# The last batch of a sandwich-norm transformer layer: up products two chunks ahead, low halves on VectorE, and norms that wait for the root alone

**Profiler page.** One profiled execution on the slowest core, in us unless ns is written; L12 is line 12 of the kernel. 1 busy time (PEld: TensorE's weight loads), 2 busy tenths in 40 slices (PEclk: granted clock), 3 DMA queues, 4 the chain that ended last, 5 costly groups with the idle time before them and its releaser, 6 DMA issues.

```text
span 474.3 us, 8011 instructions
## 1 busy us (share of the span) xinstructions
PE 413.7 (87%) x2910; PEld 342.5 (72%) x2910; DVE 288.1 (61%) x927; ACT 223.1 (47%) x341; POOL 187.5 (40%) x313
## 2 busy tenths in 40 slices
PE   5675896899899998999999989998899989758992
PEld 4464865458699985577899965587899865537991
DVE  7547987458747678358478676487476771451114
ACT  5425458763433248834342368634232478232321
POOL 7627712743513226617122256335122265032232
PEclk9886777999999999999999999999999999979996
DMA  8647000100687000202873002004960002000001
GB/s 233 232 152 160 0 1 2 45 1 1 175 227 176 1 1 19 72 1 84 213 204 78 2 0 90 1 1 150 253 133 2 1 1 90 2 0 0 1 1 44
DMA packets 32264, 33.81 MB, mean 71 GB/s; under 512 B 1889, under 2 KB 31329, under 8 KB 32225
## 3 DMA queue, kind: packets, MB, share of 16 engines
q1 hardware_dynamic: 32224, 33.30, 25.5%
HBM read 20.19 MB, written 13.11 MB: 70 GB/s over the span
## 4 chain that ended last, share of the span: by engine, by line
PE 64%; DVE 9%; POOL 8%; DMA 7%; ACT 6%; issue 3%; SPq 1%; POOLq 0%; DVEq 0%; ACTq 0%
PE ps L310 33%; PE ps L507 9%; PE ps L495 7%; PE ps L523 7%; DMA q_t<-qk_scratch 6%; DMA qk_scratch<-qk_s 2%; POOL hid_s L945 2%; ACT probs L771 2%; POOL rstd_z L918 1%; PE ps L597 1%; PE ps L557 1%; SPq L337 1%; PE ps L460 1%; DVE masked_scores L1104 1%; PE ps L566 1%
## 5 line engine op out<-in xcount | busy, mean ns | idle before, releaser
L1104 DVE CUSTOM_DVE_ANT_0 masked_scores<-ps,mask_row 128x128 bf16<-128x128 f32 (+3 forms) x256 | 115.5, 488 | 36.9 <-PE ps L495 36.1
L310 PE MATMUL ps<-xt,w_s 128*128 128x256 f32 x768 | 109.6, 287 | 1.0 <-DVE xt L1065 0.9
L310 PEld LDWEIGHTS ps<-xt,w_s 128*128 128x128 f32 x768 | 102.0, 193 | 3.6 <-DVE xt L1065 3.0
L945 POOL TENSOR_TENSOR hid_s<-gate,hid_s 128x512 fp32r<-128x512 f32 x32 | 41.1, 1284 | 132.8 <-ACT hid_s L783 132.8
L495 PE MATMUL ps<-k_t,q_t 96*128 96x128 f32 (+3 forms) x256 | 73.3, 361 | 9.3 <-DMA q_t<-qk_scratch 5.1
L771 ACT ACTIVATE probs<-ps 128x1280 f32<-128x1280 f32 x64 | 76.1, 1238 | 10.3 <-PE ps L507 9.7
L507 PEld LDWEIGHTS ps<-q_t,k_t 128*128 128x128 f32 x256 | 44.2, 195 | 30.8 <-ACT probs L771 14.8
L310 PE MATMUL ps<-w_s,hid_s 128*128 128x256 f32 x384 | 55.0, 289 | 4.1 <-POOL hid_s L945 3.7
L507 PE MATMUL ps<-q_t,k_t 128*128 128x512 f32 (+3 forms) x256 | 54.4, 338 | 4.0 <-ACT probs L771 2.2
L495 PEld LDWEIGHTS ps<-k_t,q_t 96*128 96x128 f32 x256 | 45.6, 210 | 16.8 <-DVE maxima L1104 7.0
L310 PEld LDWEIGHTS ps<-w_s,hid_s 128*128 128x128 f32 x384 | 50.5, 192 | 6.5 <-POOL hid_s L945 6.2
(11 more groups left out here) (122 smaller groups left out, 567.6 us busy)
## 6 DMA issues: line engine op xcount, KB each, us to landing
qk_scratch<-qk_s SPq DMA_DIRECT2D x28, 256.0 KB, 4.0
k_t<-qk_scratch SPq DMA_DIRECT2D x14, 384.0 KB, 5.2
q_t<-qk_scratch SPq DMA_DIRECT2D x7, 768.0 KB, 8.7
qk_scratch<-qk_s SPq DMA_DIRECT2D x7, 512.0 KB, 3.0
xa<-in_x SPq DMA_DIRECT2D x4, 512.0 KB, 9.8
xy<-in_x SPq DMA_DIRECT2D x4, 512.0 KB, 3.4
out<-xy SPq DMA_DIRECT2D x8, 256.0 KB, 2.3
o_t<-in_w SPq DMA_DIRECT2D x1, 1024.0 KB, 9.9
```

Of the source, the lines that this page charges most:

```text
L310: ins = eng.matmul(o, lhs(i), rhs(j), start=first and n == 0, stop=last and n == 2, skip_group_check=skip)
L945: pool.tensor_tensor(hid_s[:, a % 2, 1, :], gate[:, a % 2, :], hid_s[:, a % 2, 0, :].bitcast(F32), ALU.subtract).then_inc(S["hid_l"], 1)
L1104: ins = dve.tensor_tensor_reduce(masked_scores[:, SCORE_NO[n] % 2, i * keys:(i + 1) * keys], ps[:, banks[n], i * keys:(i + 1) * keys], mas ...
```

**Starting point.**

| what | value |
|---|---|
| time, median of 3 | 474.33 us (473.59 to 474.59) |
| the profiled execution | 476.22 us, span 474.3 us |
| TensorE matmul busy | 413.7 us (87%) |
| VectorE busy | 288.1 us (61%) |
| ScalarE busy | 223.1 us (47%) |
| GpSimd busy | 187.5 us (40%) |
| share of the chain that ended last: TensorE, VectorE, GpSimd, DMA, ScalarE | 64%, 9%, 8%, 7%, 6% |

**Task.**

```python
# attention: qkv, rope, causal softmax, values, output projection with bias
def ffn(x, W1, W2, W3):
    hidden = silu(x @ W1.T) * (x @ W3.T)
    hidden = fwht(hidden)              # along the 1024 hidden columns
    return hidden @ W2.T

x = x + layernorm(attention(layernorm(x)))
x = x + layernorm(ffn(layernorm(x)))
```

**Patch.** The root of a norm is one step on GpSimd and its shift another; the residual and final norms wait for the root. For the norm ahead of the feed-forward, VectorE negates the mean. In the last batch: the up products of chunk a + 2 stand before the down products of chunk a, over six banks; the low halves are made on VectorE; the last chunk goes from Silu to its low half in two halves of 256 tokens; the two final steps go by pairs of tiles; and the Silu table is loaded at the start of ScalarE's list. Context lines are cut short in the diff.

```diff
     "PE": """o0 o1 n0 n1 o2 y0 n2 o3 y1 n3 y2 i0 y3 H0 H1 i0 u0 H2 u1 u4 H3 u2 u3 u5""".split(),
-    "ACT": """n0 n1 n2 n3 N0 S N1 H0 N2 H1 N3 H2 H3 u3""".split(),
+    "ACT": """S n0 n1 n2 n3 N0 N1 H0 N2 H1 N3 H2 H3 u3""".split(),
     "DVE": """o0 o1 d0 d1 l0 o2 l1 d2 s0 o3 d3 l2 s1 v0 l3 s2 R0 R1 s3 v1 w0 R2 R3 w1 L0 L1 L2 L3""".split(),
...
             steps.append(("gate", a, 0))
+    if not units_after:
+        steps = [("gate", 0, 0)]
+        for a in range(1, HCH + 2):
+            steps += [("up", a, i) for i in range(4 if a < HCH else 0)]
+            steps += [("gate", a, 0)] if a < HCH else []
+            steps += [("down", a - 2, i) for i in range(TILES if a >= 2 else 0)]
     rest = [("unit", n, 0) for n in units]
     z = [("z", 0, 0), ("z", 0, 1), ("ln_z", 0, 0), ("z", 0, 2), ("z", 0, 3), ("ln_z", 0, 1)]
-    z += [("norm_z", 0, t) for t in range(TILES)]
     if units_after:
+        z += [("norm_z", 0, t) for t in range(TILES)]
         z += [("tail", n, 0) for n in TAIL_UNITS]
-    z += [("final", 0, t) for t in range(TILES)]
+        z += [("final", 0, t) for t in range(TILES)]
+    else:
+        for half in (0, 2):
+            z += [("norm_z", 0, half), ("norm_z", 0, half + 1), ("final", 0, half), ("final", 0, half + 1)]
     return steps + rest + z, early
...
 PROBS = 10
+
+
+def up_bank(b, a):
+    return 2 * (a % (3 if b == BATCHES - 1 else 2))
+
+
 FIRST_SELECTOR = {2: 27, 3: 38}
...
          "z0": range(2), "z1": range(2, 4)}
-LN_STEPS = {n: 2 * len(r) + 1 for n, r in NORMS.items()}
+VARIANCE_STEPS = {n: 2 * len(r) + 1 for n, r in NORMS.items()}
+LN_STEPS = {n: steps + (n[0] == "h") for n, steps in VARIANCE_STEPS.items()}
...
                     pe.wait_ge(S["qk_copied" if a == 0 else "v_copied"], (b + 2) * TILES)
-                if a >= 2 and i == 0:
-                    pe.wait_ge(S["hidden"], b * HCH + a - 1)
+                ahead = 3 if b == BATCHES - 1 else 2
+                if a >= ahead and i == 0:
+                    pe.wait_ge(S["hidden"], b * HCH + a - ahead + 1)
                 w, c = (w1_s, w3_s)[n], slice(half * TOKENS // 2, (half + 1) * TOKENS // 2)
                 for k in range(CH):
-                    ins = triple(pe, ps[:, 2 * (a % 2) + n, c], lambda s: w[:, s, k, a * P:a * P + P],
+                    ins = triple(pe, ps[:, up_bank(b, a) + n, c], lambda s: w[:, s, k, a * P:a * P + P],
                                  lambda s: xt2[:, s, k, c], k == 0 and half == 0, k == CH - 1 and half == 1, skip=True)
...
-                if t == 0:
+                if b == BATCHES - 1 and a == HCH - 1:
+                    pe.wait_ge(S["low_piece"], t // 2 + 1)
+                elif t == 0:
                     pe.wait_ge(S["hid_l"], b * HCH + a + 1)
...
                     act.wait_ge(S["hid_l"], b * HCH + a - 1)
-                act.activation(gate[:, a % 2, :], bank(2 * (a % 2)), ACT.Silu).then_inc(S["silu_done"], 1)
+                if b == BATCHES - 1 and a == HCH - 1:
+                    for half in range(2):
+                        c = slice(half * TOKENS // 2, (half + 1) * TOKENS // 2)
+                        act.activation(gate[:, a % 2, c], ps[:, up_bank(b, a), c], ACT.Silu).then_inc(S["silu_piece"], 1)
+                    return
+                act.activation(gate[:, a % 2, :], bank(up_bank(b, a)), ACT.Silu).then_inc(S["silu_done"], 1)
             def hid_high(b, a):
+                if b == BATCHES - 1 and a == HCH - 1:
+                    act.wait_ge(S["down_done"], b * HCH + a - 1)
+                    for half in range(2):
+                        c = slice(half * TOKENS // 2, (half + 1) * TOKENS // 2)
+                        act.wait_ge(S["gate_piece"], half + 1)
+                        act.activation(hid_s[:, a % 2, 0, c], gate[:, a % 2, c], ACT.Copy).then_inc(S["high_piece"], 1)
+                    return
                 act.wait_ge(S["hidden"], b * HCH + a + 1)
...
                     elif m[0] == "N":
-                        act.wait_ge(S["ln_h%d" % (t // 2)], 2 * b + 2)
+                        act.wait_ge(S["ln_h%d" % (t // 2)], b + 1)
                         act.activation(y[:, t, :], xr[:, t, :], ACT.Identity, scale=rstd["h"][:, t:t + 1],
...
                         hid_high(b, n)
-                        if n == HCH - 1:
+                        if n == HCH - 1 and b < BATCHES - 1:
                             act.activation(spare[:, :], minus_half[:, 0:1], ACT.Exp)
...
                 tiles = slice(NORMS[which][0], NORMS[which][-1] + 1)
+                pool.wait_ge(S["var_" + which], b * LN_STEPS[which] + VARIANCE_STEPS[which])
+                pool.tensor_tensor(rstd[which[0]][:, tiles], mv[which][:, :, 1], minus_half[:, tiles], ALU.pow)\
+                    .then_inc(S["root_" + which], 1)
+
+            def shift_of(b, which):
+
+                tiles = slice(NORMS[which][0], NORMS[which][-1] + 1)
                 r, s = rstd[which[0]][:, tiles], shift[which[0]][:, tiles]
-                pool.wait_ge(S["var_" + which], (b + 1) * LN_STEPS[which])
-                pool.tensor_tensor(r, mv[which][:, :, 1], minus_half[:, tiles], ALU.pow)\
-                    .then_inc(S["root_" + which], 1)
                 pool.wait_ge(S["root_" + which], b + 1)
-                pool.tensor_tensor(s, mv[which][:, :, 0], r, ALU.mult)\
-                    .then_inc(S["ln_" + which], 1)
                 if which[0] == "h":
-                    pool.wait_ge(S["ln_" + which], 2 * b + 1)
-                    pool.tensor_scalar(s, s, -1.0, None, ALU.mult).then_inc(S["ln_" + which], 1)
+                    pool.wait_ge(S["var_" + which], (b + 1) * LN_STEPS[which])
+                pool.tensor_tensor(s, mv[which][:, :, 0], r, ALU.mult).then_inc(S["ln_" + which], 1)
                 if which[0] == "z":
                     pool.wait_ge(S["ln_" + which], 2 * b + 1)
+                    pool.wait_ge(S["ln_y" + which[1]], b + 1)
                     pool.tensor_tensor(s, s, shift["y"][:, tiles], ALU.add).then_inc(S["ln_" + which], 1)
...
                         root(b + 1, "x")
+                        shift_of(b + 1, "x")
                 for m in order["POOL"]:
...
                         root(b, {"v": "y", "w": "h"}[m[0]] + m[1])
+                        shift_of(b, {"v": "y", "w": "h"}[m[0]] + m[1])
                 for kind, n, i in steps:
-                    if kind == "gate":
+                    if kind == "gate" and b < BATCHES - 1:
                         hid_low(b, n)
...
                         root(b, "z%d" % i)
+                        if b == BATCHES - 1:
+                            shift_of(b, "z%d" % i)
+                        elif i == 1:
+                            shift_of(b, "z0")
+                            shift_of(b, "z1")
...
             root(0, "x")
+            shift_of(0, "x")
             pool.wait_ge(S["eye_in"], 16)
...
                 dve.tensor_scalar(mv[which][:, :, 1], mv[which][:, :, 1], EPS, None, ALU.add).then_inc(done, 1)
+                if which[0] == "h":
+                    dve.tensor_scalar(mv[which][:, :, 0], mv[which][:, :, 0], -1.0, None, ALU.mult).then_inc(done, 1)
...
-                        dve.wait_ge(S["ln_y%d" % (t // 2)], b + 1)
+                        dve.wait_ge(S["root_y%d" % (t // 2)], b + 1)
                         dve.scalar_tensor_tensor(out=xr[:, t, :], in0=projected(t), scalar=rstd["y"][:, t:t + 1],
...
+            def hid_low(b, a):
+                dve.wait_ge(S["hid_h"], b * HCH + a + 1)
+                dve.tensor_tensor(hid_s[:, a % 2, 1, :], gate[:, a % 2, :], hid_s[:, a % 2, 0, :].bitcast(F32),
+                                  ALU.subtract).then_inc(S["hid_l"], 1)
+
+            def last_gate(b, a):
+                halves = [slice(half * TOKENS // 2, (half + 1) * TOKENS // 2) for half in range(2)]
+                for half, c in enumerate(halves):
+                    dve.wait_ge(S["silu_piece"], half + 1)
+                    dve.tensor_tensor(gate[:, a % 2, c], gate[:, a % 2, c], ps[:, up_bank(b, a) + 1, c], ALU.mult)\
+                       .then_inc(S["gate_piece"], 1)
+                for half, c in enumerate(halves):
+                    dve.wait_ge(S["high_piece"], half + 1)
+                    dve.tensor_tensor(hid_s[:, a % 2, 1, c], gate[:, a % 2, c], hid_s[:, a % 2, 0, c].bitcast(F32),
+                                      ALU.subtract).then_inc(S["low_piece"], 1)
+
             def feed_forward(b, steps):
                 for kind, n, i in steps:
-                    if kind == "gate":
+                    if kind == "gate" and b == BATCHES - 1 and n == HCH - 1:
+                        last_gate(b, n)
+                    elif kind == "gate":
                         dve.wait_ge(S["silu_done"], b * HCH + n + 1)
-                        dve.tensor_tensor(gate[:, n % 2, :], gate[:, n % 2, :], bank(2 * (n % 2) + 1), ALU.mult)\
+                        dve.tensor_tensor(gate[:, n % 2, :], gate[:, n % 2, :], bank(up_bank(b, n) + 1), ALU.mult)\
```

(7 more changed lines are left out.)

**Forecast.** In the last batch the serial chain over the engines was taken to set the time, as no other batch's work fills TensorE. Terms 1.35 + 3.6 + 0.8 + 0.7 = 6.4 us gave 467.9 us, range 465.9 to 470.4.

**Outcome.** The kernel now needs 1.6% less time.

The kernel with the change took 467.60 us, median of 4 (464.76 to 469.34); before it took 474.46 us, median of 4. The ratio is 0.984, 95% interval 0.981 to 0.987: faster, by 6.9 us. The profiled execution took 467.97 us, with a span of 466.0 us.

The account below looks back on a forecast made before the run.

Parts of the forecast that it names:

- The largest term: Last batch's feed-forward: with ups two chunks ahead, TensorE's waits of 1.27 and 1.98 us vanish and the last downs speed up; 3.6 us.
- The norm chain: Last batch's norms: Silu table load moved ahead, no waits for shift or negation; first up product 1.35 us sooner.
- The end: Last batch's end: root-only norms and earlier finals end VectorE 0.5 us sooner, one store left perhaps 0.3 us; 0.8 us.
- The other batches: Norms of the batches before the last: fillers on TensorE hide most of the gain, leaving 0.7 us.
- The feared way to slower: VectorE's 0.69 us subtractions before the next gate delay every chunk, 5.5 us returns: 474.9 us; chance of slower 0.02.

**Why the prediction was right, and where its terms were not.**

Predicted were 467.9 us (465.9 to 470.4); measured were 467.6 us. The largest term, TensorE's waits in the last batch, was right in its mechanism and nearly in its size. That the total came within 0.3 us is partly luck: other terms were off, and disturbances of the size of the errors, which the prediction did not have, met them. All stretches below are differences of start times in one trace; "copy" is the first copy of a batch's attention output, "transpose" the last batch's first transpose of it, "u1" and "u3" the starts of the first and the third up group, "z" the first final statistics.

| kernel | start to copy 1 | copy 1 to 2 | copy 2 to 3 | copy 3 to transpose | transpose to u1 | u1 to u3 | u3 to z | z to end |
|---|---|---|---|---|---|---|---|---|
| before | 91.45 | 100.67 | 100.76 | 115.47 | 16.41 | 5.21 | 35.76 | 8.57 |
| the change | 89.04 | 100.24 | 100.11 | 116.31 | 14.91 | 5.99 | 31.98 | 7.42 |
| feed-forward part undone | 89.90 | 99.99 | 100.09 | 114.11 | 14.91 | 5.72 | 35.72 | 7.46 |
| order and banks alone undone | 89.61 | 100.18 | 100.08 | 113.99 | 14.90 | 5.44 | 33.59 | 7.41 |
| shorter passes alone undone | 91.44 | 99.98 | 100.07 | 113.95 | 14.91 | 5.50 | 32.93 | 7.42 |
| 16 idle products added ahead of the ups | 91.11 | 100.23 | 100.17 | 113.98 | 14.91 | 3.78 | 31.97 | 7.45 |
| norms undone | 89.41 | 100.69 | 100.85 | 115.06 | 15.83 | 5.50 | 31.97 | 8.59 |
| table load put back | 91.28 | 99.95 | 100.58 | 116.36 | 15.95 | 5.29 | 31.97 | 7.42 |

**The main cause: TensorE no longer waits for the low halves in the last batch.** The prediction put 3.6 us on it. From the third up group to the final statistics the time fell from 35.76 to 31.98 us, by 3.78 us, and with this part alone undone it was 35.72 us, with TensorE's waits of 1.26 and 1.97 us back, and the kernel took 470.1 us instead of 467.6 us. The step was right, but it gave the gain to one of two halves, the up products two chunks ahead. With the order and the banks alone undone, the shorter passes (a low half of 0.69 us on VectorE against 1.28 us on GpSimd, the last chunk in halves) lose only 1.61 us (33.59 - 31.98); with the passes alone undone, the order loses only 0.95 us; with both undone, 3.74 us. Either half does most of the work, the order somewhat more, and their worths don't add. This is the largest gain in one place. By the medians of whole executions it can't be ranked against the norms of all batches together: with this part undone the kernel took 2.5 us more, with the norms undone 3.1 us more.

The Trainium skill, GPSIMD Engine Reference, section 4.1 (Engine selection), says that elementwise work with two inputs belongs on VectorE and takes about twice as long on GpSimd. The trace agrees: 1.28 us against 0.69 us for the same subtraction. The runs add what that was worth where other work covers it: with the up products two chunks ahead, the slower subtraction and the undivided last chunk together cost 0.95 us.

**The norm chain: the start was read rightly, its worth was not.** The prediction took 1.35 us off the first up product. It starts 1.50 us sooner (14.91 against 16.41 us), but the first 18 up products and what lies between them then take 5.99 us instead of 5.21 us, so that 0.72 us is left (21.62 against 20.90 us to the third group). Three other traces whose code is the same up to there reached the third group after 20.34 to 20.63 us, so 0.7 to 1.3 us is left. What was left out is the clock. Busy time by stretch from the first to the third up group (us of the stretch, busy us and instructions of the five engine columns, then granted clock, DMA share, GB/s), before, in the change, and with the order and banks alone undone:

```profile
424.76:429.97 5.21, 4.28 (x23) 4.04 (x23) 0.85 (x2) 0.77 (x2) 0.00 (x0) 0.69 0.00 0
...
420.61:426.60 5.99, 5.06 (x22) 4.66 (x22) 0.85 (x2) 0.77 (x2) 0.00 (x0) 0.52 0.00 0
...
418.76:424.20 5.44, 4.50 (x23) 4.27 (x23) 0.85 (x2) 0.77 (x2) 0.00 (x0) 0.66 0.00 0
```

In the change it was granted at 0.52, near the lower level of 1.2 GHz, after a stretch in which TensorE was busy for 2.04 of 6.11 us. With 16 idle products in that stretch the clock stayed at 1.00, the first up product started at the same 14.91 us, and the third group came 3.78 us later, 1.7 to 2.2 us sooner than without them. With the table load put back the first up product came 1.04 us later and the third group 0.3 to 0.9 us later: the products that start later run less of their time at the lower clock (0.68 was granted over them). So the 1.28 us load, which stood in full in the chain of waits, was worth 0.3 to 0.9 us.

The Trainium skill, ScalarE: Activation LUTs, section "What ACT_TABLE_LOAD costs", has 1283 ns for the load and some 1380 ns of drain with it. The load is 1.28 us in the trace too; but with it put back, from the end of the normalisation ahead of it to the next one passed 1.52 us (420.44 to 421.96 us), with 0.20 us of that for the small Silu that calls it. No drain of that size shows here.

**The end: right in kind, somewhat small.** 0.8 us was predicted for roots alone, finals by pairs and one store at the end. From the final statistics to the end of the span it took 7.42 us instead of 8.57 us, 1.15 us less, and with the norms undone 8.59 us. VectorE's part of it fell from 5.74 to 4.89 us, where 0.5 us had been put; what follows VectorE fell by 0.3 us, as put.

**The other batches: the largest miss.** The prediction gave 0.7 us, on the ground that TensorE's idle products hide the shorter norms. With the new norms the first two stretches from copy to copy are shorter by 0.4 to 0.7 us and 0.6 to 0.7 us (the second leaves out the run with the table load put back, 100.58 us), the third, without a clock dip, by 1.4 to 1.5 us. With the norms undone they were 100.69, 100.85 and 115.06 us again, and the kernel took 470.7 us. But the third holds more than norms. There TensorE waits for a transfer before the next batch's first scores; the two rows are of the kernel before and of the one with the feed-forward part undone, which has the new norms:

```profile
339.29 0.66 PE L495 MATMUL ps<-k_t,q_t 96*128 96x128 f32 x4 [1.40 <-DMA q_t<-qk_scratch]
...
335.49 0.66 PE L511 MATMUL ps<-k_t,q_t 96*128 96x128 f32 x4 [0.78 <-DMA q_t<-qk_scratch]
```

The wait was 0.97 us with the norms undone and 0.50 to 0.78 us in the four undisturbed traces with the new norms. Taken without it the stretch is 114.07 us before, 114.09 us with the norms undone and 113.33 to 113.48 us with the new norms. So the norms are worth 0.6 to 0.8 us there too, and 1.6 to 2.2 us in the first three batches, two to three times the 0.7 us.

The place was missed: before, the chain of waits between a feed-forward and the next attention went through the final norm (start us, us, what), since score products of the next batch wait for the PSUM bank that it frees.

```profile
280.80 0.67 POOL rstd_z L918
...
282.44 0.49 DVE xy L1192
...
282.97 0.50 PE ps L495
```

In the change the chain there goes from the down products to the scores, past the norm. How much of the gain belongs to which norm was not run apart.

**What made the total come out.** The stretches together gain 7.3 to 8.4 us (0.7 to 1.3, 3.78, 1.15, and 1.6 to 2.2), but the medians differ by 6.9 us. The third batch took part of it in some executions: with the change and with the table load put back it took 116.3 and 116.4 us, where the other four with the new norms took 114.0 to 114.1 us. In both TensorE had waited longer for the transfer:

```profile
335.56 0.66 PE L511 MATMUL ps<-k_t,q_t 96*128 96x128 f32 x4 [1.46 <-DMA q_t<-qk_scratch]
...
337.80:341.00 3.20, 3.20 (x18) 3.20 (x16) 2.09 (x15) 0.77 (x2) 0.00 (x0) 0.50 0.32 101
```

These rows are of the change (1.53 us with the table load put back). The clock then stood at 0.50, its lower level, for 3.2 us, and taken without the wait the stretch is still 1.4 to 1.5 us longer than in the other four. That the wait brought the dip is not shown: in the trace of before, a wait of 1.40 us was followed by none. Behind the three longest waits (1.40, 1.46 and 1.53 us) stands the transfer ahead of it, from qk_s to qk_scratch: in the chains of waits it took 4.71 to 4.77 us in the traces of before, of the change and with the table load put back, and 3.20 to 3.23 us in the other five. So it follows neither the norms nor the change, and why it differs is open. The start, which the change leaves as it was, took 89.0 to 91.4 us in seven profiles of kernels that are the same there or nearly so; so the 2.4 us that the change's profile won there over that of before are not the change's. How often each occurs is not known from single profiles, and the missing 0.4 to 1.5 us are not settled further.

**The feared way to slower did not come.** VectorE's subtractions stand ahead of the next gate, but the products ran without a stop: 264 in 31.96 us, 121 ns each.

**What to carry to other kernels.**

A wait of TensorE for a serial chain can be covered by other products or shortened in its passes; where one of the two nearly closes it, the other adds little, so undo them one by one before crediting either. An earlier start after a quiet stretch is worth what the granted clock leaves of it: read the clock of the stretch behind it (0.52 here) before counting microseconds, and consider idle products, which were worth 1.7 to 2.2 us in the stretch behind them here. Look for a short norm at the seam between two stages, where it frees a buffer for the next stage, and not only inside the stage that it belongs to.

**What was not expected of the hardware.**

The first six qkv products, which are the same in all kernels, took 1.65 or 1.66 us in four traces and 2.76 to 2.93 us in the other four, where the clock granted from 14 to 18 us was 0.57 to 0.62, against 0.76 to 1.00 in the first four. The start up to the first output copy took 89.0 to 89.9 us in the first four and 91.1 to 91.5 us in the others. So a point of the run where nothing had been changed goes with up to 2.4 us of a single execution; medians of few executions and the spans of two profiles can't tell differences of that size, the stretches of a trace can. But a stretch too can hold a transfer that takes 3.2 or 4.7 us in the same code, so its waits have to be read before its length is put down to a change. Taking 1.28 us out of the chain of waits moved the work behind it by 1.04 us, and the end of that work by 0.3 to 0.9 us.
